# Two cross-attention layers of a perceiver: order of the round, mask by one product and a factor, output heads picked by VectorE

## The diff under test

The order of a round becomes scores (g+4), what uses the shared bank, attend (g), keys and values (now g+6), turn (g+1); the ring of value tiles grows from 6 to 7. In layer 4 the mask becomes one set of four products that adds -2^100 to masked scores, in place of two sets that add 2^100 and take it away again; VectorE's pass for the maxima then multiplies by a factor (1, or what makes -2^100 the mask's value) in place of adding a fill. The attended tile is no longer copied by ScalarE and multiplied with four masked copies of the output weights in sixteen products: VectorE multiplies it with the head groups' mask, sums over the four groups, and one product of 128x128 follows. The last tile's last column is turned before the last attend, and the next layer's normalised rows are spread over the last rounds.

```diff
-    X_BANK, T_BANK, AV, RING, PROBS, V_RING = 4, 5, 7, 4, 5, 6
+    X_BANK, T_BANK, AV, RING, PROBS, V_RING = 4, 5, 7, 4, 5, 7
...
-        self.o = two("o", 512)
+        self.own_heads, self.o = sb("own_heads", [P, 512]), sb("o", [P, P])
...
@@ pe
-        for g in range(1, 5):
+        for g in range(1, 6):
             self.keys_values(e, g)
+            if g == 5:
+                break
             self.scores(e, g - 1)
...
         for g in range(BATCH):
             t, b = g // BPT, g % BPT
-            if g + 5 < BATCH:
-                self.keys_values(e, g + 5)
             if g + 4 < BATCH:
                 self.scores(e, g + 4)
...
+            if g + 1 == BATCH:
+                self.turn_last(e, t)
             self.attend(e, g)
+            if g + 6 < BATCH:
+                self.keys_values(e, g + 6)
             if g + 1 < BATCH:
                 self.turn_probs(e, g + 1)
-        self.turn_last(e, NT - 1)
         self.output(e, NT - 1)
@@ scores
-            for n in range(2):
-                for r in range(4):
-                    rows = slice(32 * r, 32 * r + 32)
-                    i = e.matmul(self.bank[r][:, 0:CTX], self.tiled_ident[n][rows, :], self.lift[t % 2][rows, b * CTX:(b + 1) * CTX],
-                                 start=False, stop=n == 1)
-                    if n:
-                        i.then_inc(self.scored.up(), 1)
+            for r in range(4):
+                rows = slice(32 * r, 32 * r + 32)
+                e.matmul(self.bank[r][:, 0:CTX], self.tiled_ident[rows, :], self.sink[t % 2][rows, b * CTX:(b + 1) * CTX],
+                         start=False, stop=True).then_inc(self.scored.up(), 1)
@@ attend
-        self.o_ready.wait_ge(e, t)
+        self.o_taken.wait_ge(e, t)
@@ output
-        x, o = self.bank[self.X_BANK], self.o[t % 2][:, :].rearrange("p (b c q) -> p b c q", b=BPT, c=4)
+        x = self.bank[self.X_BANK]
         self.take_x(e, self.bo_added, t + 1)
-        self.o_ready.wait_ge(e, t + 1)
         self.diag_ready.wait_ge(e, t + 1)
         self.v_loaded[t % 2].wait_ge(e, 4 * (t // 2 + 1))
-        self.wo_ready.wait_ge(e, 2)
         e.matmul(x[:, 0:P], self.p_diag[:, :], self.v_last[t % 2][:, :], start=True, stop=False)
-        for c in range(4):
-            for b in range(BPT):
-                i = e.matmul(x[b * SEQ:(b + 1) * SEQ, 0:P], o[:, b, c], self.wo4[:, c * P:(c + 1) * P], start=False, stop=c == 3, tile_position=(0, b * SEQ))
-        i.then_inc(self.output_done.up(), 1)
+        self.o_ready.wait_ge(e, t + 1)
+        e.matmul(x[:, 0:P], self.o[:, :], self.wo[:, :], start=False, stop=True).then_inc(self.output_done.up(), 1)
@@ act
         for g in range(BATCH):
-            if g + 5 < BATCH:
-                self.copy_keys_values(e, g + 5)
             if g + 3 < BATCH:
                 self.exponentials(e, g + 3)
+            if g + 6 < BATCH:
+                self.copy_keys_values(e, g + 6)
...
-            if g % BPT == 3:
-                t = g // BPT
-                self.attended.wait_ge(e, g + 1)
-                self.output_done.wait_ge(e, t - 1)
-                e.copy(self.o[t % 2][:, :], bank[self.AV][:, :]).then_inc(self.o_ready.up(), 1)
             if g + 1 < BATCH:
                 self.copy_pT1(e, g + 1)
@@ dve
                 self.row_maxes(e, g + 4)
+            if g + 1 == BATCH:
+                self.spread_last(e, t)
+            if b == 3:
+                self.take_own_heads(e, t)
             if g + 1 < BATCH:
                 self.copy_pT0(e, g + 1)
+            if b == 3:
+                self.sum_heads(e, t)
...
-            if g + 2 == BATCH:
-                for q in range(3):
-                    self.next_rows(e, q)
-        self.spread_last(e, NT - 1)
+            if BATCH - 4 < g < BATCH - 1:
+                self.next_rows(e, g - BATCH + 3)
+        self.next_rows(e, 2)
         self.add_bo(e, NT - 1)
@@ row_maxes
-            add = self.fill[t % 2][:, b * CTX:(b + 1) * CTX]
+            with_mask, op = self.factor[t % 2][:, b * CTX:(b + 1) * CTX], ALU.mult
...
+    def take_own_heads(self, e, t):
+        by_head = lambda x: x.rearrange("p (b c q) -> p b c q", b=BPT, c=4)
+        self.attended.wait_ge(e, BPT * (t + 1))
+        e.tensor_tensor(by_head(self.own_heads[:, :]), by_head(self.bank[self.AV][:, :]),
+                        self.of_group[:, :].unsqueeze(1).unsqueeze(3).to_broadcast([P, BPT, 4, SEQ]), ALU.mult).then_inc(self.o_taken.up(), 1)
+
+    def sum_heads(self, e, t):
+        self.output_done.wait_ge(e, t)
+        e.drain()
+        e.tensor_reduce(self.o[:, :].rearrange("p (b q) -> p b q", b=BPT), self.own_heads[:, :].rearrange("p (b c q) -> p b q c", b=BPT, c=4),
+                        AX.X, ALU.add).then_inc(self.o_ready.up(), 1)
@@ pool
-            if g + 5 < BATCH:
-                self.put_k_last(e, g + 5)
+            if g + 6 < BATCH:
+                self.put_k_last(e, g + 6)
...
-        e.tensor_scalar(self.lift[t % 2][:, :], self.mask_u8[:, :], -self.BIG, self.BIG, ALU.mult, ALU.add)
+        e.tensor_scalar(self.sink[t % 2][:, :], self.mask_u8[:, :], self.BIG, -self.BIG, ALU.mult, ALU.add)
...
-        e.tensor_scalar(self.fill[t % 2][:, :], self.mask_u8[:, :], -to, to, ALU.mult, ALU.add)
+        e.tensor_scalar(self.factor[t % 2][:, :], self.mask_u8[:, :], 1.0 - f, f, ALU.mult, ALU.add)
```

More of the change, by code:

```diff
@@ L40 @@
     "pick_ready": "diag_ready", "logit_ready": "bo_added", "logit_mm": "scored", "gated_ready": "nbias_ready", "gate_ready": "A_ready",
-    "ga_ready": "inverted", "k_added": "bias_products", "k_rot": "diag_ready",
+    "o_taken": "folded_M", "ga_ready": "inverted", "k_added": "bias_products", "k_rot": "diag_ready",
 }
@@ L782, in __init__ @@
         self.head_mask, self.of_group = sb("head_mask", [P, H]), sb("of_group", [P, 4])
-        self.tiled_ident, self.ident32 = [sb("tiled_ident", [P, P], BF16) for _ in range(2)], sb("ident32", [P, SEQ])
-        self.wo_heads, self.wo4 = sb("wo_heads", [P, H * P]), sb("wo4", [P, 4 * P])
+        self.tiled_ident, self.ident32 = sb("tiled_ident", [P, P], BF16), sb("ident32", [P, SEQ])
+        self.wo_heads = sb("wo_heads", [P, H * P])
         self.k_last, self.v_lastT = sb("k_last", [P, BATCH]), sb("v_lastT", [P, BATCH])
@@ L797, in __init__ @@
         self.pT = [two("pT0", 512), two("pT1", 512)]
-        self.o = two("o", 512)
+        self.own_heads, self.o = sb("own_heads", [P, 512]), sb("o", [P, P])
         if mask is not None:
             self.mask_u8 = sb("mask_u8", [P, BPT * CTX], U8)
-            self.lift, self.fill = [sb("lift", [P, BPT * CTX], BF16) for _ in range(2)], two("fill", BPT * CTX)
+            self.sink, self.factor = [sb("sink", [P, BPT * CTX], BF16) for _ in range(2)], two("factor", BPT * CTX)
         else:
@@ L807, in __init__ @@
         self.prep_mm, self.prep_act, self.prep_pool = sig("folded", 8), sig("last_ready", 4), sig("fold_ready", 1)
-        self.v_rows_ready, self.wo_ready = sig("v_rows_ready", 4), sig("wo_ready", 2)
+        self.v_rows_ready, self.wo_ready = sig("v_rows_ready", 4), sig("wo_ready", 1)
         self.v_stored = sig("v_stored", 1, 16)
@@ L816, in __init__ @@
         self.probs_turned, self.pT0_ready, self.pT1_ready = sig("probs_turned", 2 * G), sig("pT_ready", G), sig("pT1_ready", G)
-        self.attended, self.o_ready = sig("attended", G), sig("U_ready", NT)
+        self.attended, self.o_taken, self.o_ready = sig("attended", G), sig("o_taken", NT), sig("U_ready", NT)
         self.last_turned, self.diag_ready = sig("last_turned", NT), sig("diag_ready", NT)
@@ L984, in act @@
                 self.exponentials(e, g - 2)
+        self.copy_keys_values(e, 5)
         self.copy_pT1(e, 0)
         for g in range(BATCH):
-            if g + 5 < BATCH:
-                self.copy_keys_values(e, g + 5)
             if g + 3 < BATCH:
                 self.exponentials(e, g + 3)
+            if g + 6 < BATCH:
+                self.copy_keys_values(e, g + 6)
             if g + 4 == BATCH:
@@ L1046, in dve @@
                 self.prep_pool.wait_ge(e, 1)
-                e.tensor_tensor(self.wo4[:, :].rearrange("p (c d) -> p c d", c=4), self.wo[:, :].unsqueeze(1).to_broadcast([P, 4, P]),
-                                self.of_group[:, :].unsqueeze(2).to_broadcast([P, 4, P]), ALU.mult).then_inc(self.wo_ready.up(), 1)
             if g == 2:
@@ L1098, in row_maxes @@
             self.mask_mapped.wait_ge(e, t + 1)
-            add = self.fill[t % 2][:, b * CTX:(b + 1) * CTX]
+            with_mask, op = self.factor[t % 2][:, b * CTX:(b + 1) * CTX], ALU.mult
         else:
-            add = self.zeros[:, :]
+            with_mask, op = self.zeros[:, :], ALU.add
         for r in range(4):
             self.scored.wait_ge(e, 4 * g + r + 1)
-            i = e.tensor_tensor_reduce(self.probs[v][:, r * CTX:(r + 1) * CTX], self.bank[r][:, 0:CTX], add, 1.0, -3.0e38, ALU.add, ALU.max,
```

(28 more changed lines are left out.)

## The program it belongs to

```python
def _L1_xattn_ref(q, k, v, mask, Wq, bq, Wk, bk, Wv, bv, Wo, bo):       # layer 4
    qh, kh, vh = proj(q, Wq, bq), proj(k, Wk, bk), proj(v, Wv, bv)
    scores = jnp.einsum('bhqd,bhkd->bhqk', qh, kh) / np.sqrt(D_K)
    scores = jnp.where(mask, scores, jnp.float32(-1000000000.0))
    attn = jax.nn.softmax(scores, axis=-1)
    out = jnp.einsum('bhqk,bhkd->bhqd', attn, vh)
    out = out.transpose(0, 2, 1, 3).reshape(b, -1, D_MODEL)
    return jnp.einsum('bsd,ed->bse', out, Wo) + bo

def _L3_xattn_ref(q, k, v, Wq, Wk, Wv, Wp, bp):                          # layer 10
    q_proj = (q @ Wq).reshape(B, T, N_HEAD, HEAD_DIM)
    k_proj, v_proj = k @ Wk, v @ Wv
    wei = jnp.einsum('bqhd,bkd->bhqk', q_proj, k_proj) * scale
    p = jax.nn.softmax(wei, axis=-1)
    out = jnp.einsum('bhqk,bkd->bqhd', p, v_proj).reshape(B, T, C)
    return out @ Wp + bp

x = x + layer(_layernorm(x), ctx_1024, ctx_1024, ...)
```

## The kernel as it stood

| | |
|---|---|
| median of 3 runs | 3051.18 us |
| the profiled execution's own time | 3049.31 us |
| its span | 3047.6 us |
| granted TensorE clock, mean over the span | 0.952 |
| busy share of the span: PE, DVE, ACT, POOL | 92%, 55%, 43%, 23% |

### One profiled run, no edit

How to read it: one execution, slowest core, us unless ns; L and a number is a source line. 1 busy time by engine, 2 the same in 40 slices (tenths; PEclk the granted TensorE clock), 3 DMA queues, 4 the chain that set the end, 5 groups by cost and what they waited for, 6 DMA issues and landing times.

```text
span 3047.6 us, 71215 instructions
## 1 busy us (share of the span) xinstructions
PE 2814.9 (92%) x27607; PEld 1820.8 (60%) x27607; DVE 1681.1 (55%) x5590; ACT 1318.8 (43%) x3578; POOL 702.0 (23%) x1554
## 2 busy tenths in 40 slices
PE   8999998897999989998689997789999999999898
PEld 7888885565567766665467774544444444444465
DVE  5777777665166657568646765832233232232544
ACT  4665564542278852348448884411121121121321
POOL 2444440000077750024016662000000000000000
PEclk9999999998999998878769998989999999999999
DMA  5111110000021110320011113040000000000000
GB/s 131 49 48 45 48 38 9 2 3 6 0 64 48 46 28 3 81 93 2 5 44 41 39 27 143 2 137 1 1 1 1 1 1 1 1 1 1 1 1 14
DMA packets 125911, 92.16 MB, mean 30 GB/s; under 512 B 41283, under 2 KB 122566, under 8 KB 124230
## 3 DMA queue, kind: packets, MB, share of 16 engines
q1 hardware_dynamic: 125574, 87.61, 10.2%
HBM read 83.89 MB, written 3.67 MB: 29 GB/s over the span
## 4 chain that ended last, share of the span: by engine, by line
PE 51%; issue 8%; DVE 7%; POOL 4%; ACT 2%; POOLq 2%; DVEq 2%; ACTq 0%
PE banks L3454 24%; POOL probs L1220 3%; PE banks L927 2%; PE banks L3877 2%; PE banks L3868 2%; PE banks L3866 2%; PE banks L908 1%; POOLq L1221 1%; PE banks L936 1%; PE banks L895 1%; PE banks L3509 1%; PE banks L3464 1%; PE banks L2382 1%; PE banks L1998 1%; PE banks L246 1%
## 5 line engine op out<-in xcount | busy, mean ns | idle before, releaser
L1020 ACT ACTIVATE probs<-probs,nbias 128x257 f32<-128x257 f32 x512 | 254.8, 507 | 0.1
L1220 POOL TENSOR_SCALAR probs<-probs,rinv 128x257 f32<-128x257 f32 x512 | 236.9, 482 | 31.1 <-DVE rinv L1115 27.8
L3454 PE MATMUL banks<-Wz,hT 128*64 128x256 f32 x2048 | 226.4, 379 | 0.0
L3454 PE MATMUL banks<-Wn,hT 128*64 128x512 f32 x1024 | 225.4, 592 | 0.0
L3454 PE MATMUL banks<-Wr,hT 128*64 128x512 f32 x1024 | 225.2, 592 | 0.0
L3727 POOL COPY rb<-hT 128x512 f32<-128x512 f32 x32 | 35.8, 1118 | 797.8 <-ACT hT L3530 773.6
L3454 PEld LDWEIGHTS banks<-Wz,hT 128*64 128x64 f32 x2048 | 147.1, 137 | 87.6 <-issue 18.3
L3696 DVE TENSOR_TENSOR pr<-hb,banks 128x512 f32<-128x512 f32 x32 | 22.0, 688 | 298.0 <-PE banks L3509 298.0
L718 POOL TENSOR_SCALAR probs<-probs,rinv 128x257 f32<-128x257 f32 x256 | 120.1, 482 | 207.3 <-DVE rinv L658 206.7
L3454 PEld LDWEIGHTS banks<-Wr,hT 128*64 128x64 f32 x1024 | 73.6, 137 | 132.5 <-issue 127.9
L3454 PEld LDWEIGHTS banks<-Wn,hT 128*64 128x64 f32 x1024 | 70.9, 137 | 129.5 <-issue 129.5
(11 more groups left out here) (647 smaller groups left out, 6408.1 us busy)
## 6 DMA issues: line engine op xcount, KB each, us to landing
kvT<-in_ctx_T SPq DMA_DIRECT2D x192, 128.5 KB
kv<-in_ctx SPq DMA_DIRECT2D x64, 128.0 KB
kv<-in_ctx SPq DMA_DIRECT2D x32, 256.0 KB
W<-in_L_ffn_W_T SPq DMA_DIRECT2D x2, 2048.0 KB
Wr<-in_L_ffn_w_hh_T SPq DMA_DIRECT2D x1, 4096.0 KB
Wn<-in_L_ffn_w_hh_T SPq DMA_DIRECT2D x1, 4096.0 KB
Wz<-in_L_ffn_w_hh_T SPq DMA_DIRECT2D x1, 4096.0 KB
v_last<-v_last SPq DMA_DIRECT2D x192, 8.0 KB, 1.6
```

Of the source, the lines that this page charges most:

```text
L1020: i = e.activation(s, s, ACT.Exp, bias=self.nbias[v][:, r:r + 1], scale=self.scale, accum_out=self.rows_sum[v][:, r:r + 1])
L1220: e.tensor_scalar(s, s, self.rinv[v][:, r:r + 1], 1.0, ALU.mult, ALU.mult)
L3454: mm = e.matmul(self.bank[b][hf * BATCH:(hf + 1) * BATCH, 0:n], lhs, rhs, start=start, stop=stop, tile_position=(0, hf * BATCH))
```

## A guess before measuring

TensorE was taken to bound both layers. Mask about 12.6 us, output 22 and order 27 made about 62 us; about a quarter off left 47, so 3004 us was predicted, from 2984 to 3032.

## On the chip

The kernel now needs 0.7% less time.

The kernel after took 3025.89 us, median of 4 runs (3021.84 to 3034.58), beside 3050.32 us for the kernel before. The ratio is 0.993, with a 95% interval of 0.9908 to 0.9953: about 21 us faster by the ratio, 24 us by the medians. 3004 us was forecast, so about half of the 47 us came.

What follows compares the result with a forecast made beforehand.

Steps and rivals of the forecast that it cites:

- The output product: Both layers, TensorE: one full product replaces a tile's sixteen small ones, saving 0.7 us a tile, 22 us over 32 tiles.
- The waits for ScalarE's copy of the values: Keys and values moved behind attend remove these waits: 1.2 us a tile in layer 10, 0.5 in layer 4, 27 us.
- The mask: Layer 4, TensorE: one of two sets of mask products goes, halving 25.2 us of busy time, about 12.6 us saved.
- VectorE's passes: Two added VectorE passes over 128x512, about 0.69 us each, should fit where VectorE now waits for the scores.
- the quarter taken off the whole sum: About a quarter off the 62 us sum, as not all will show: 47 us left, some 1.5 us a tile.
- The way the forecast saw it end slower: VectorE's passes in series with attend and turn, removed products becoming waits: adds 44 us, 3095 us; chance of slower 0.06.
- The bank behind a shorter output: After a projection or an output, the keys have only the attend to hide VectorE's reading of the bank; no size given.

## Review

### Why the forecast held only half

The kernel was forecast 47 us faster and came out 24 us faster by the medians (0.993, 0.9908 to 0.9953). The forecast added 27 us for the order of the round, 22 for the output and 12.6 for the mask, and took a quarter off. **The largest part of the gain is the output's one product in place of sixteen: it saves 24 us of TensorE's time, some 11 us net of what VectorE's new work takes back (the two layers took 512.60 us, and 523.75 with the old output put back). The main cause of the shortfall is that the new order, forecast at 27 us, gave 5 us in the tiles: it removed little that TensorE's products had waited for, and it has a price of its own.**

- **The output product: right.** It was put at 0.7 us a tile. The round with the output went from 4.68 to 3.92 us in layer 4 and from 4.57 to 3.81 in layer 10 between the kernel with the old output put back and the one after: 0.76 us, 24 us over 32 tiles.
- **The waits for ScalarE's copy of the values: the step that failed.** The order was to remove them. They were priced at 1.2 us a tile in layer 10 and 0.5 in layer 4, 27 us in all, from a mark of 0.49 us idle before the weight load of the output. That is idle time of the weight loads, not of the products. In the kernel after, where nothing holds the bank, the same weight load is idle for 0.33 us while the scores stream. From scores to output it was 0.81 us before and 0.65 after: a wait of 0.16. With the query projection (0.80 to 0.65) and the turned last column (0.90 to 0.65) that is 0.56 us a tile in layer 10, less than half of what was forecast. In layer 4, where the mask's products already covered most of the copy, the same three started 0.36, 0.36 and 0.45 us after those products before and 0.33 each with the new order alone: 0.18 us a tile. The Trainium skill's page "TensorE: Matmul & The Clock Gate" (Step-by-step: what each phase is for) says that weight loads can run ahead of products in flight while the products keep their order. The trace of the kernel after agrees: the load for the values' first product starts at 1694.06 while the keys' product runs, 0.21 us ahead of its own product at 1694.27.
- **The order has a price of its own, which was missing.** Keys behind attend hold the next product off for 0.53 us instead of 0.43; 0.04 us of that stays in every round. After an output the keys wait 0.12 us for VectorE. That is 0.28 us a tile. The order also gave something that nobody had forecast: in the first round of a tile of layer 10, the product behind attend came 0.75 us after it before, and 0.62 with the new order (0.57 where nothing is awaited). These add up: 0.56 + 0.13 - 0.28 is 0.41 us a tile gained in layer 10, and 0.18 - 0.28 is 0.10 lost in layer 4. With the new order alone, mask and output as before, a tile took 15.57 us in layer 4 (15.47 before) and 14.73 in layer 10 (15.14); the kernel gained about 7 us (0.9977, 0.9958 to 0.9997), ends of the layers included, not 27.
- **The mask: right in kind, half in size.** 0.8 us a tile was taken from halving the busy time. But the second set of four products starts while the first runs: before, the attend began 0.33 us after the eight mask products started, and with one set the next product begins 0.22 us after the four. That is 0.11 us a round, 0.44 a tile; 0.42 was measured between the kernel with the new order alone and the one that also has the new mask, about 6.7 us in all instead of 12.6.
- **VectorE's passes: they did not quite fit in its idle time.** The forecast gave them 0.69 us each and no cost of their own; the quarter taken off the whole sum, 15 us, was for all that might not show. The sum over the four head groups takes 1.08 us. The first pass stands before VectorE's half of the turned probabilities and the second before the next maxima. Cut to 128 columns, they gave back 0.25 us a tile in layer 4 and 0.30 in layer 10, so about 9 us, and 1.2 us at each layer's end. The way the forecast saw it end slower, the passes wholly in series at 44 us, is ruled out.
- **The bank behind a shorter output.** The forecast said that after an output only the attend would hide VectorE's reading. In three tiles of each layer it does not: VectorE is in the next layer's statistics, and the tile is 0.77 us longer in layer 4, 0.39 in layer 10: 3.5 us. The old, longer output had hidden that.

The sum of the tiles, in us, counted as 16 whole tiles a layer: order -0.10 x 16 + 0.41 x 16 = 5; mask 0.42 x 16 = 6.7; output (15.15 - 14.36) x 16 + (14.73 - 13.92) x 16 = 25.6, of which 24.3 in the rounds that hold it; less passes 8.8, less long tiles 3.5: 25. The two layers together lost 29.3 us in the profiled executions. The rest of 4 us lies mostly in their ends, whose order changed: from the last product of the last turn to the next layer's first product it was 7.84 us (layer 4) and 7.16 us (layer 10) before, with 2.5 and 1.2 us of it at a granted clock of 0.5 (1.2 GHz), and 5.88 us in both after. With the new order alone, ends included, it was 4.61 and 4.60 us. The new order of the ends by itself was not run.

The clock doesn't make this difference at the start of layer 10, which runs at 0.5 for two stretches of 12 and 7 us both before and after. It does bear on the kernel with the new order alone, where one stretch of 8 us is left: with the same code in layer 10 that layer took 256.94 us there and 260.98 us in the kernel with the old output, though a tile takes 14.73 us in both.

### What to carry to other kernels

Price a wait on TensorE between the starts of two products in a row, and compare with a round in which nothing is awaited. Idle time marked before a weight load is no price, since products can run beside it (here 0.49 us was marked and 0.16 was lost); nor is half the busy time of products that run side by side the gain of dropping half of them. When a product on a shared bank gets shorter, look at what the engine that reads the bank does in that very round, in the rare rounds too.

### What the runs showed that was not expected

- A sum over four groups of 32 columns, 128x512 to 128x128, took VectorE 1.077 us, while the product of the same 128x512 with a mask took 0.683 us. The Trainium skill's page "VectorE: DVE Perf Modes" puts `tensor_reduce` and fp32 `tensor_tensor` at the same basic rate (The perf-mode tier table). Its 691 ns for an fp32 `tensor_tensor` add of 512 columns (The TRN2 errata) agrees with the 0.683 us here. The rate by itself does not give the 1.077 us of the sum, and why it takes that was not tested.
- Moving a product in the queue changed its own length: the keys' two passes held the next product off for 0.43 us behind transposes and 0.53 us behind small products. Why was not tested.
